# Scaling and adding the local block on VectorE instead of Pool in the linear stage

## What was changed

The addition moves from Pool to VectorE. The separate scaling of `loc` goes away as an operation of its own: one fused operation for each of the four tiles multiplies `loc` by the reciprocal and adds the tile of `e`. On VectorE it stands after the low part of the key features and before the output additions. Pool is left with the scaling of `e` and the splits.

```diff
-            def add_local(g, n):                                   # Pool
-                pool.wait_ge(rlocal_done, STEPS * g + n + 1)
-                pool.tensor_tensor(loc[:, n % 2, :, :], loc[:, n % 2, :, :],
-                                   rden[:, n % 2, 0, :].unsqueeze(2).to_broadcast([P, TPS, P]),
-                                   ALU.mult).then_inc(pool_step, 1)
-                pool.wait_ge(pool_step, (1 + TPS) * (STEPS * g + n + 1))
-                for i in DOWN:
-                    w = e[:, n % 2, E_AT[i] + P * i:E_AT[i] + P * i + P]
-                    last = pool.tensor_tensor(w, w, loc[:, n % 2, i, :], ALU.add)
-                last.then_inc(normed, 1)
...
                 if linear and (not last or n + 1 < STEPS):
                     q_features_lo(g, n + 1)
-                if linear and (not last or n < STEPS):
-                    add_local(g, n)
                 split_piece(weights_lo, g, n, last)
...
+            def add_local(g, n):                                   # VectorE
+                dve.wait_ge(rlocal_done, STEPS * g + n + 1)
+                dve.wait_ge(pool_step, TPS * (STEPS * g + n + 1))
+                for i in DOWN:
+                    w = e[:, n % 2, E_AT[i] + P * i:E_AT[i] + P * i + P]
+                    last = dve.scalar_tensor_tensor(out=w, in0=loc[:, n % 2, i, :], scalar=rden[:, n % 2, 0, i:i + 1],
+                                                    in1=w, op0=ALU.mult, op1=ALU.add)
+                last.then_inc(normed, 1)
...
                 if projects:
                     k_features_lo(g, n + 1)
+                if scored:
+                    add_local(g, n)
                 out_step(g, n)
```

## The program it belongs to

```python
x = x + 0.5 * ffn(layernorm(x))
x = x + attn(layernorm(x))          # the linear stage, below
x = x + 0.5 * ffn(layernorm(x))

# attn, by blocks of 64 tokens
attn  = softmax(q_b @ k_b.T * SCALING)           # inside a block
local = attn @ v_b
phi   = lambda z: clip(elu(z * ps + pb) + 1, 0, 10)
S, Z  = S + phi(k).T @ v, Z + phi(k).sum()       # running over the blocks
glob  = (phi(q) @ S) / max(phi(q) @ Z, EPS)
out   = (local + glob) @ Wo + bo
```

## Baseline

| | |
|---|---|
| time, median of 3 (lowest to highest) | 3171.83 us (3165.62 to 3173.04) |
| the profiled execution: its time, its span | 3168.69 us, 3167.1 us |
| busy over the span: PE, DVE, ACT, POOL | 2804.4, 2106.4, 1671.1, 1602.8 us |
| busy from 1600 to 1750 us, in the linear stage: PE, DVE, ACT, POOL | 144.44, 122.30, 99.99, 98.71 us of 150 |
| granted clock of TensorE in that stretch | 1.00 |
| POOL, scaling of `loc`, 128x512 | 64 times, mean 1453 ns |
| POOL, addition to `e`, 128x128 | 256 times, mean 460 ns |

### One profiled run, no edit

The page is one execution under the profiler, slowest core; times in us unless marked ns, Lnnn a source line. Parts: engine busy times, 40 slices in busy tenths (PEclk is TensorE's granted clock), DMA queues, the critical chain, the costliest instruction groups (busy, mean ns, idle before and its releaser), DMA issues. The chain is left out here.

```text
span 3167.1 us, 60061 instructions
## 1 busy us (share of the span) xinstructions
PE 2804.4 (89%) x17738; PEld 2495.4 (79%) x17800; DVE 2106.4 (67%) x5096; ACT 1671.1 (53%) x4311; POOL 1602.8 (51%) x1890
## 2 busy tenths in 40 slices
PE   5999999997899608999999999599999999789980
PEld 4888888886799607888888888488888888679980
DVE  6555555555787847788887887555555555577774
ACT  4555555554544306666676676355555555454440
POOL 2534344443574856676676766233223232257567
PEclk9999999999999859999999999799999999999995
DMA  4424332123284420000000000000000000118553
GB/s 135 160 96 142 114 128 101 50 89 116 113 256 145 137 85 21 5 18 8 18 12 5 18 1 1 27 15 14 15 11 18 1 14 1 59 69 292 171 156 98
DMA packets 149675, 232.35 MB, mean 73 GB/s; under 512 B 17585, under 2 KB 123698, under 8 KB 142962
## 3 DMA queue, kind: packets, MB, share of 16 engines
q1 hardware_dynamic: 91936, 113.57, 10.6%
q0 software_dynamic: 25312, 85.55, 8.7%
q10 hardware_dynamic: 32114, 29.24, 2.7%
HBM read 134.20 MB, written 94.11 MB: 72 GB/s over the span
## 5 line engine op out<-in xcount | busy, mean ns | idle before, releaser
L575 POOL TENSOR_TENSOR f2at_e<-f2at_e,f2at_rden 128x512 f32<-128x512 f32 (+3 forms) x256 | 176.3, 720 | 479.2 <-DVE f2at_rden L1019 479.2
L575 POOL TENSOR_TENSOR f1at_e<-f1at_e,f1at_rden 128x512 f32<-128x512 f32 (+3 forms) x256 | 176.2, 718 | 367.7 <-DVE f1at_rden L1019 367.7
L575 POOL TENSOR_TENSOR aa_e<-aa_e,aa_rden 128x512 f32<-128x512 f32 (+3 forms) x256 | 214.1, 864 | 137.2 <-DVE aa_rden L1026 137.2
L848 ACT ACTIVATE f2at_e<-f2at_s_ps,f2at_nmax 128x512 f32<-128x512 f32 (+3 forms) x256 | 132.7, 525 | 126.5 <-DVE f2at_nmax L993 126.4
L848 ACT ACTIVATE f1at_e<-f1at_s_ps,f1at_nmax 128x512 f32<-128x512 f32 (+3 forms) x256 | 132.7, 525 | 126.2 <-DVE f1at_nmax L993 126.2
L993 DVE TENSOR_REDUCE f2at_nmax<-f2at_s_ps 128x1 f32<-128x512 f32 (+3 forms) x256 | 113.1, 483 | 101.0 <-PE f2at_s_ps L701 100.9
L993 DVE TENSOR_REDUCE f1at_nmax<-f1at_s_ps 128x1 f32<-128x512 f32 (+3 forms) x256 | 113.1, 483 | 100.8 <-PE f1at_s_ps L701 100.7
L1010 DVE CUSTOM_DVE_ANT_0 aa_e<-aa_s_ps,block_mask 128x384 f32<-128x384 f32 (+3 forms) x256 | 120.5, 490 | 71.2 <-PE aa_s_ps L86 62.8
L1036 DVE TENSOR_TENSOR f2at_pt_lo<-f2at_t_ps,f2at_pt_hi 128x384 fp32r<-128x384 f32 (+1 forms) x192 | 103.6, 595 | 96.3 <-ACT f2at_pt_hi L866 96.3
L1036 DVE TENSOR_TENSOR f1at_pt_lo<-f1at_t_ps,f1at_pt_hi 128x384 fp32r<-128x384 f32 (+1 forms) x192 | 103.6, 595 | 96.3 <-ACT f1at_pt_hi L866 96.3
L972 DVE SCALAR_TENSOR_TENSOR aa_relu_z<-aa_exp_z,aa_relu_z 128x512 f32<-128x512 f32 x128 | 156.2, 1220 | 5.3 <-ACT aa_relu_z L837 5.3
(11 more groups left out here) (542 smaller groups left out, 11579.2 us busy)
## 6 DMA issues: line engine op xcount, KB each, us to landing
yrows<-f1at_zero SPq DMA_DIRECT2D x21, 1792.0 KB, 9.1
wsplit<-f1at_split_cut POOLq DMA_DIRECT2D x16, 1088.0 KB
f1m_ws<-wsplit SPq DMA_DIRECT2D x16, 1088.0 KB, 7.8
f2m_ws<-wsplit SPq DMA_DIRECT2D x16, 1088.0 KB, 7.3
yrows<-f1m_yo ACTq DMA_DIRECT2D x111, 128.0 KB
yrows<-f2m_yo ACTq DMA_DIRECT2D x111, 128.0 KB
f1at_split_raw<-wraw_in POOLq DMA_DIRECT2D x18, 608.0 KB, 6.3
wshared<-f1at_split_cut POOLq DMA_DIRECT2D x2, 1088.0 KB
```

What stands on the lines that cost most here:

```text
L575: last = pool.tensor_tensor(w, w, rden[:, n % 2, int(linear), i:i + 1].to_broadcast([P, WIDTH[i]]), ALU.mult)
L848: last = act.activation(e[:, buf, E_AT[i]:E_AT[i] + WIDTH[i]], s_ps[:, (SU * n + unit) % S_BANKS, start:start + WIDTH[i]], ACT.Exp, bias=n ...
```

## A guess before measuring

It took TensorE as close to full in the linear stage, VectorE not far behind (144.44 and 122.30 of 150 us). 48 short steps by 0.55 us gave +26 us, less 5 us: about 3193 us, range 3166 to 3217 us.

## Timing with the edit

The edit cost 0.93% of the run time.

| | before | after |
|---|---|---|
| time, median of 4 each (lowest to highest) | 3172.43 us (3165.62 to 3183.74) | 3200.4 us (3195.87 to 3210.68) |
| ratio to the kernel before, 95% interval | | 1.0093 (1.0077 to 1.0109) |
| the profiled execution: its time, its span | 3168.69, 3167.1 us | 3195.87, 3194.3 us |
| from the first to the last first linear block of the 64 steps | 766.67 us | 800.07 us |
| busy over the span: DVE, POOL | 2106.4, 1602.8 us | 2178.0, 1412.7 us |

The kernel became slower by 0.9%, and the whole loss lies in the linear stage: 800.07 - 766.67 = 33.4 us there, and 27.2 us over the span of the two profiled executions.

The account below looks back on a forecast made before the run.

Parts of the forecast that it names:

- Pool gives the additions up: Linear stage: Pool loses scaling and four additions; 5 us taken off for transposes and steps that absorb some.
- VectorE takes them: Short linear steps: four fused operations on VectorE delay 48 steps by 0.55 us each, +26 us.
- The length of the new work: VectorE, linear stage: four fused 128x128 operations cost an estimated 0.85 to 1.2 us.
- 0.41 us of it fits into VectorE's idle time, the rest, near 0.55 us, puts off the first linear block: Short linear steps: of about 1.0 us added, 0.41 fits idle time before the first linear block; near 0.55 delays it.
- the credit for Pool: TensorE, linear stage: transposes stop waiting on Pool's last addition, 0.22 us a step; 5 us taken off, absorbing steps included.
- the earlier transposes don't win it back: Linear stage: VectorE's delay returns as later features; transposes freed of a 0.22 us wait don't recover it.
- so the next scores start on time: Linear stage: the additions come after the low part of the key features on VectorE, so the next scores aren't delayed.

## Afterwards

### Why the prediction was nearly right in its number and missed the main cause

The prediction gave 3193 us with a range of 3166 to 3217 us, and slower as the likeliest outcome. Measured were 3200.4 us, 1.0093 of the kernel before (1.0077 to 1.0109). The main cause is one that it did not name. With `add_local` gone from Pool, the splits of the attention weights (`weights_lo`), next in Pool's queue, began right behind the low part of the query features, beside the key features on VectorE. The same kernel with only these splits held back until the additions are done took 3168.84 us: 31.6 us less, which is the whole loss and a little more (the little more can be collisions that the kernel before had itself, in the last section). The additions themselves are paid for on VectorE about as dearly as they were on Pool.

Three steps lead from the kernel before to the kernel after, by way of a kernel that leaves the additions out and one that has them on VectorE with the splits held back. The stage is the time from the first to the last first linear block, by one profile of each kernel:

| step | prediction | whole kernel, medians | stage |
|---|---|---|---|
| Pool gives the additions up | -5 us | -30.1 us | -23.9 us |
| VectorE takes them | +26 us | +25.7 us | +26.3 us |
| the weight splits move up in Pool's queue | not named | +31.6 us | +31.0 us |
| sum | +21 us | +27.1 us | +33.4 us |

- **The length of the new work: right.** Four fused 128x128 operations were put at 0.85 to 1.2 us; they take 1.05 us from the start of the first to the start of what follows.
- **"0.41 us of it fits into VectorE's idle time, the rest, near 0.55 us, puts off the first linear block": right.** With the splits held back, a plain short step (one without the output projection, not behind one with it, and without a split) takes 10.38 us without the additions and 10.95 us with them, 0.57 us more. TensorE loses the time where the prediction said, before the third unit of scores, which begins 0.94 us behind the last matmul of the second instead of 0.36. Short steps behind a long one go from 10.36 to 10.96 us in the same way, long ones stay at 16.05 us. A second set of the same four operations, into a spare tile, lengthened such steps by its full 1.05 us and the kernel by 62.4 us.
- **The step that was mis-sized: the credit for Pool, and with it "the earlier transposes don't win it back".** The prediction read 0.22 us a step for the transposes that no longer wait on Pool's last addition, and took off 5 us in all. With the additions on neither engine, plain short steps take 10.38 us in place of 10.86: 0.48 us. The long steps gain as much (16.53 to 16.04 us, with the additions on VectorE too), the short ones behind a long one nothing (10.38 and 10.36). 32 such short steps and 16 long ones by 0.48 us is 23 us, which the 23.9 us of the stage bear out. So in a plain short step the transposes win back 0.48 of the 0.57 us, and 10.86 became 10.95 us. The wait was larger than its row: the profile puts it at 0.28 us in such a step, but the transposes began 0.57 us behind the last matmul of the scores and now begin 0.11 us behind it, 0.46 us sooner. The idle time counts from the end of that matmul's record, 0.27 us behind its start, by when the transposes would have begun. The lines are from a plain short step of the kernel before:

```profile
1489.89 0.27 PE L86 MATMUL aa_s_ps<-aa_phi_hi,aa_phi_lo 128*128 128x128 f32 x1
1490.44 1.31 PE L724 MATMUL aa_t_ps<-ident,aa_e 128*128 128x128 f32 x10 [0.28 <-POOL aa_e L591]
```

- **The step that failed: "so the next scores start on time".** It looked at the place of the new operations on VectorE alone and not at what moved up on Pool. Beside a 128x1024 split the key features take 2.50 instead of 0.43 us, and TensorE waits 1.8 us for them.

The 31.0 us that the two profiles show in the stage between early and late splits divide so: seven steps with a 128x1024 piece, 14.3 us; nine short steps with two 128x256 pieces and the first step of the stage, 7.6 + 1.0 us; and 8.1 us in four steps at a lower granted clock of TensorE, each right behind a step with a stall of 1.8 us. That last part comes from one profile of each kernel, and that the stall caused the lower clock is not shown: each of the two kernels also has one such step at the start of a group (19.7 us at a granted clock of 0.91). The near hit was luck: a credit that was too small by 19 us (in the stage; 25 us by the medians) hid most of a term of 31 us that was missing.

What the splits and the key features contend for can't be seen directly; the lengths suggest that one holds the other up. The key features, begun inside a split, end 0.29 us after it, and operations that read PSUM keep their length beside the same split (the first linear block, 0.55 us). The Trainium skill, SBUF — State Buffer, section "Who interferes with whom", says that GpSimd and VectorE share a pair of SBUF ports as an exclusive lock held for the whole instruction; `tensor_scalar` can take it in a two-port mode, and an operation of VectorE with two SBUF inputs contends with one of GpSimd that reads SBUF. The trace agrees as to both kinds: 2.50 us for the key features, a `tensor_scalar`, and 1.11 in place of 0.69 us for their low part, which has two SBUF inputs. It doesn't show that the first comer always keeps the lock throughout: the split had begun 0.63 us ahead of the key features and still took 2.84 instead of 2.37 us, though a split that held up a 128x4 operation in the kernel before kept its 2.36 us.

### What to carry to other kernels

When an operation leaves an in-order queue, everything behind it moves up: list what it will now run beside, not only what it frees. Price a wait by the starts of the operations and not by the idle time alone: here a wait that the profile put at 0.28 us was worth 0.48 us a step. An idle gap on one engine may belong to the very wait that the change removes, and then it is not room for the work that moves there. Here a single wait that puts the next Pool operation behind the additions again turned a loss of 0.9% into no loss (0.9988 of the kernel before, 0.9976 to 1.0).

### What the runs showed of the hardware

- Work of Pool and of VectorE that has nothing to do with each other can hold each other up, VectorE's by several times its length: a `tensor_scalar` of 128x512 went from 0.43 to 2.50 us beside a 128x1024 subtraction on Pool, and that subtraction from 2.37 to 2.84 us. The loss is inside the recorded length and not in the idle time before it.
- Size is no protection. In the kernel before, a `tensor_scalar` of 128x4 took 1.82 us in place of 0.17, beside the 2.36 us split of the output weights on Pool. So the kernel before was not free of the collision: all its seven large pieces held this operation for 1.67 to 1.83 us, and the short step behind the one in which the piece of the output weights begins took 11.60 us on average. With the additions on VectorE and the splits held back until they are done, the pieces begin earlier in the step and miss it (the operation takes 0.17 us in every step), and the same step takes 10.96 us.

```profile
1639.26 1.82 DVE L1024 TENSOR_SCALAR aa_den<-aa_den 128x4 f32<-128x4 f32 x1
```

```profile
1638.69 2.36 POOL L567 TENSOR_TENSOR aa_wo_lo<-aa_raw_vo,aa_wo_hi 128x1024 fp32r<-128x1024 f32 x1
```

- A stall of TensorE of 1.8 us was in some cases followed by a lower granted clock. The kernel after has seven steps with such a stall. Against the kernel with the splits held back, the next step took 3.0 us more twice and 1.0 us more twice, at a mean granted clock of 0.76 to 0.92, and nothing more three times, at 1.00. In the kernel with early splits and no additions it was two of seven (0.86 and 0.88).
